# Two-tile TensorE loop, reading a staging tile that GpSimd fills, in a pairwise-interaction kernel

**Trace summary.** The page is one execution under the profiler, slowest core; times in us unless marked ns, Lnnn a source line. Parts: engine busy times, 40 slices in busy tenths (PEclk is TensorE's granted clock), DMA queues, the critical chain, the costliest instruction groups (busy, mean ns, idle before and its releaser), DMA issues.

```text
span 147.5 us, 5826 instructions
## 1 busy us (share of the span) xinstructions
PE 124.9 (85%) x2584; PEld 115.3 (78%) x2584; DVE 74.3 (50%) x179; ACT 69.7 (47%) x152; POOL 8.2 (6%) x18
## 2 busy tenths in 40 slices
PE   0899594967587999999998999999998999999640
PEld 0898594956576899989997899999987999999540
DVE  4144634327163646656563663746556566563540
ACT  3153370633353715565647337375565265644420
POOL 3000000000000033000000060000000400000000
PEclk9999999999999999999999999999999999999998
DMA  5999999999999999999999999999999999999965
GB/s 143 398 436 440 417 424 417 432 431 357 427 424 427 409 430 418 424 426 436 424 416 431 420 420 424 414 436 420 435 420 427 420 416 389 417 410 420 431 265 199
DMA packets 6633, 59.63 MB, mean 404 GB/s; under 512 B 961, under 2 KB 1497, under 8 KB 2784
## 3 DMA queue, kind: packets, MB, share of 16 engines
q1 hardware_dynamic: 5712, 57.34, 93.4%
q0 software_dynamic: 912, 2.16, 3.9%
HBM read 28.31 MB, written 31.19 MB: 403 GB/s over the span
## 4 chain that ended last, share of the span: by engine, by line
PE 81%; issue 7%; ACT 3%; DVE 3%; DMA 2%; DVEq 0%
PE gram_ps L216 38%; PE tr_ps L192 35%; PE tr_ps L232 8%; DMA tile_x<-in_x_dram 2%; DVE pairs L316 2%; ACT gram L299 1%; ACT xT L270 1%; ACT gram L294 1%; DVE gram L282 0%; ACT gram L278 0%; DVEq L47 0%; DVEq L309 0%
## 5 line engine op out<-in xcount | busy, mean ns | idle before, releaser
L192 PE MATMUL tr_ps<-ident,tile_x 128*128 128x128 f32 x432 | 56.8, 285 | 9.1 <-issue 4.5
L216 PE MATMUL gram_ps<-xT 128*53 128x52 f32 x2048 | 57.9, 214 | 5.6 <-issue 5.5
L216 PEld LDWEIGHTS gram_ps<-xT 128*53 128x53 f32 x2048 | 53.5, 129 | 11.2 <-issue 10.8
L192 PEld LDWEIGHTS tr_ps<-ident,tile_x 128*128 128x128 f32 x432 | 49.3, 146 | 11.4 <-issue 9.9
L270 ACT COPY xT<-tr_ps 128x512 f32<-128x512 f32 x64 | 39.3, 640 | 38.6 <-PE tr_ps L192 38.0
L270 DVE COPY xT<-tr_ps 128x384 f32<-128x384 f32 x64 | 34.6, 558 | 37.5 <-PE tr_ps L192 35.0
L294 DVE COPY gram<-gram_ps 117x416 f32<-117x416 f32 x16 | 9.5, 592 | 22.3 <-PE gram_ps L216 22.3
L299 DVE COPY gram<-gram_ps 26x416 f32<-26x416 f32 x32 | 18.7, 584 | 0.8
L294 ACT COPY gram<-gram_ps 117x416 f32<-117x416 f32 x15 | 7.6, 505 | 22.0 <-PE gram_ps L216 22.0
L232 PE MATMUL tr_ps<-ident,gram 117*128 117x117 f32 x104 | 14.0, 285 | 2.5 <-DVE gram L282 1.3
L232 PEld LDWEIGHTS tr_ps<-ident,gram 117*128 117x128 f32 x104 | 12.6, 207 | 4.0 <-DVE pairs L316 1.5
(11 more groups left out here) (5 smaller groups left out, 0.6 us busy)
## 6 DMA issues: line engine op xcount, KB each, us to landing
out_dram<-tile_x SPq DMA_DIRECT2D x16, 1728.0 KB, 34.4
tile_x<-in_x_dram SPq DMA_DIRECT2D x14, 1728.0 KB, 18.4
out_dram<-pairs POOLq DMA_DIRECT2D x3, 658.1 KB, 12.3
tile_x<-in_x_dram SPq DMA_DIRECT2D x3, 448.0 KB, 4.2
tile_x<-in_x_dram SPq DMA_DIRECT2D x1, 896.0 KB, 7.5
tile_x<-in_x_dram SPq DMA_DIRECT2D x1, 832.0 KB, 9.0
out_dram<-pairs SPq DMA_DIRECT2D x1, 702.0 KB, 4.3
tile_x<-in_x_dram SPq DMA_DIRECT2D x1, 384.0 KB, 5.7
```

What stands on the lines that cost most here:

```text
L192: last = nc.tensor.transpose(tr_ps[fill % 2][:, half, f - f0, :], tile_x[slot][:, f, :], ident[:])
L216: last = nc.tensor.matmul(gram_ps[g][HALF_ROW * h:HALF_ROW * h + half_rows, q, 0:half_cols], two.rearrange("p b f -> p (b f)")[:, 1:HALF * ...
```

**Timings so far.**

| what | value |
|---|---|
| time, median of 3 runs | 150.38 us (149.6 to 150.93) |
| the profiled execution: its own time, its span | 149.34 us, 147.5 us |
| TensorE matmul busy; weight load busy | 124.9 us (85%); 115.3 us (78%) |
| VectorE, ScalarE, GpSimd busy | 74.3 us, 69.7 us, 8.2 us |
| moved by DMA | 59.63 MB, mean 404 GB/s |
| DMA rate from 50 to 110 us; in the last two of 40 slices | 424 GB/s; 265 and 199 GB/s |
| instruction DMA, the larger queue | 6 packets, 0.10 MB |
| a load of one tile, a store of one tile, issue to landing (median) | 18.4 us, 34.4 us |
| chain that ended last | TensorE 81%, issue 7%, ScalarE 3%, VectorE 3%, DMA 2% |

**Task.**

```python
# r_embeddings: (2048, 27, 128) float32
interactions = jnp.einsum('bfd,bgd->bfg', embeddings, embeddings)
flat_interactions = interactions[:, _TRIU_I, _TRIU_J]   # 351 pairs f < g
flat_embeddings = embeddings.reshape(B, -1)              # 3456 values
return jnp.concatenate([flat_embeddings, flat_interactions], axis=1)
```

**Modification.** TensorE's loop body now holds two tiles, and the loop makes eight passes. It transposes each tile from 2 on out of one staging tile, which GpSimd fills from the slot by two copies (features 0 to 13, then 14 to 26); each copy signals `staged[h]` and waits until the tile before it has been transposed out of that half. Tiles 0 and 1 are transposed from their slots. A load into a slot waits for `staged` in place of the transposes. GpSimd's stores of the pairs go between the two copies of tiles 8, 12 and 14.

```diff
+        stage = sb("stage", [P, feats, dim])
...
-                    sp.wait_ge(tr_filled, filled(tr_fill(t, units - 1)))
+                    if t < 2:
+                        sp.wait_ge(tr_filled, filled(tr_fill(t, units - 1)))
+                    else:
+                        for h in range(2):
+                            sp.wait_ge(staged[h], t - 1)
                     sp.wait_ge(x_stored[t % slots], 16 * (t // slots + 1))
                     load(t + slots)
...
+            def stage_half(t, h):
+                wait_tile(pool, t, h)
+                if t >= 3:
+                    pool.wait_ge(tr_filled, filled(tr_fill(t - 1, per_half * (h + 1) - 1)))
+                f0, f1 = half_cut[h], half_cut[h + 1]
+                nc.gpsimd.tensor_copy(stage[:, f0:f1, :], tile_x[t % slots][:, f0:f1, :]).then_inc(staged[h], 1)
...
+            for t in range(2, tiles):
+                stage_half(t, 0)
+                for s, at in ((0, 8), (1, 12), (2, 14)):
+                    if t == at:
+                        store_super(s)
+                stage_half(t, 1)
...
+            def transpose_next(m, g, i, h):
+                pe.wait_ge(staged[g], SUPER * i + 2 * h + m)
+                transpose_half(stage, m, g, i, h)
...
-            with pe.Fori(0, rounds) as r:
-                with pe.Fori(0, 2) as p:
-                    i = r * 2 + p
-                    for m in range(SUPER):
+            with pe.Fori(0, supers) as i:
+                with pe.Fori(0, SUPER // 2) as h:
+                    for m in range(2):
                         for g in range(gram_units):
-                            with pe.If(p == 0):
-                                transpose_next(m + 1, m, g, r, i)
-                            with pe.Else():
-                                if m + 1 < SUPER:
-                                    transpose_next(SUPER + m + 1, m, g, r, i)
-                                else:
-                                    with pe.If(r == 0):
-                                        transpose_next(0, m, g, r, i)
+                            if m == 0:
+                                with pe.If(i * 2 + h == 0):
+                                    pe.wait_ge(tile1_half[g], 16)
+                                    transpose_half(tile_x[1], m, g, i, h)
+                                with pe.Else():
+                                    transpose_next(m, g, i, h)
+                            else:
+                                with pe.If(i * 2 + h != 2 * supers - 1):
+                                    transpose_next(m, g, i, h)
                             if m == 0 and g == 0:
-                                with pe.If(i == 0):
-                                    for s in range(2):
-                                        pe.sem_inc(tr_copied[s], 2 * units // 2)
-                                with pe.Else():
-                                    turn(units + 2, i, i - 1)
-                            gram_products(m, g, i)
+                                with pe.If(h == 0):
+                                    with pe.If(i == 0):
+                                        for s in range(2):
+                                            pe.sem_inc(tr_copied[s], 2 * units // 2)
+                                    with pe.Else():
+                                        turn(units + 2, fills * i, SUPER * i)
+                            gram_products(m, g, i, h)
```

More of the change, by code:

```diff
@@ L66, in build @@
         tile0_part = [sem(f"tile0_part{u}") for u in range(units)]
-        tile1_half = sem("tile1_half")
+        tile1_half = [sem(f"tile1_half{h}") for h in range(2)]
         x_loaded = [sem(f"x_loaded{s}") for s in range(slots)]
+        staged = [sem(f"staged{h}") for h in range(2)]
         x_stored = [sem(f"x_stored{s}") for s in range(slots)]
@@ L106, in rows, with wait_tile @@
             return ap[bass.ds(t * P, P)]
+        def wait_tile(eng, t, h):
+            if t == 0:
+                for u in range(per_half * h, per_half * (h + 1)):
+                    eng.wait_ge(tile0_part[u], 16)
+            elif t == 1:
+                eng.wait_ge(tile1_half[h], 16)
+            else:
+                eng.wait_ge(x_loaded[t % slots], 16 * (t // slots + (1 if t % slots > 1 else 0)))
         def pairs_out(s):
@@ L117, in load, with wait_loaded @@
                 sp.dma_start(tile_x[t % slots][:], rows(x, t)).then_inc(x_loaded[t % slots], 16)
+            def wait_loaded(t):
+                wait_tile(sp, t, 0)
+                if t < 2:
+                    wait_tile(sp, t, 1)
             def store(t):
-                if t == 0:
-                    for u in range(units):
-                        sp.wait_ge(tile0_part[u], 16)
-                else:
-                    sp.wait_ge(x_loaded[t % slots], 16 * (t // slots) + (0 if t % slots == 0 else 16))
-                    if t == 1:
-                        sp.wait_ge(tile1_half, 16)
+                wait_loaded(t)
                 dst = rows(out, t)[:, 0:flat].rearrange("p (f d) -> p f d", f=feats)
@@ L132, in _ @@
                 sp.dma_start(tile_x[0][:, f0:f1, :], x[0:P, f0:f1, :]).then_inc(tile0_part[u], 16)
-            for h, landed in enumerate((x_loaded[1], tile1_half)):
+            for h in range(2):
                 f0, f1 = half_cut[h], half_cut[h + 1]
-                sp.dma_start(tile_x[1][:, f0:f1, :], x[P:2 * P, f0:f1, :]).then_inc(landed, 16)
+                sp.dma_start(tile_x[1][:, f0:f1, :], x[P:2 * P, f0:f1, :]).then_inc(tile1_half[h], 16)
             for t in range(2, slots):
@@ L138, in _ @@
             for t0 in range(0, tiles - slots, SUPER):
-                for t in range(t0, t0 + SUPER):
+                run = range(t0, t0 + SUPER)
+                for t in run:
                     store(t)
-                for t in range(t0, t0 + SUPER):
-                    sp.wait_ge(tr_filled, filled(tr_fill(t, units - 1)))
+                for t in run:
+                    if t < 2:
+                        sp.wait_ge(tr_filled, filled(tr_fill(t, units - 1)))
+                    else:
+                        for h in range(2):
+                            sp.wait_ge(staged[h], t - 1)
                     sp.wait_ge(x_stored[t % slots], 16 * (t // slots + 1))
@@ L172, in _, with store_super @@
             most = P - P // 16
-            for s in range(supers - 1):
+            def stage_half(t, h):
[4 more added lines that the diff above has]
+                nc.gpsimd.tensor_copy(stage[:, f0:f1, :], tile_x[t % slots][:, f0:f1, :]).then_inc(staged[h], 1)
+            def store_super(s):
                 steer(2 * s, FIRST_ENGINE)
@@ L179, in _, with wait_slot_free, transpose_unit, transpose_half @@
                 store_pairs(s, most, P)
+            for t in range(2, tiles):
[4 more added lines that the diff above has]
+                stage_half(t, 1)
         @block.tensor
         def _(pe):
-            def wait_slot_free(fill, i=0):
-                pe.wait_ge(tr_copied[fill % 2], fills * i + 2 * (fill // 2))
-            def transpose_unit(slot, u, fill, i=0):
+            def wait_slot_free(fill, before=0):
+                pe.wait_ge(tr_copied[fill % 2], before + 2 * (fill // 2))
+            def transpose_unit(src, u, fill, before=0):
                 if fill >= 2:
-                    wait_slot_free(fill, i)
+                    wait_slot_free(fill, before)
                 for half, (f0, f1) in enumerate(halves(u)):
                     for f in range(f0, f1):
-                        last = nc.tensor.transpose(tr_ps[fill % 2][:, half, f - f0, :], tile_x[slot][:, f, :], ident[:])
+                        last = nc.tensor.transpose(tr_ps[fill % 2][:, half, f - f0, :], src[:, f, :], ident[:])
                 last.then_inc(tr_filled, 1)
[L195 to L201, removed]
-                for u in (2 * g, 2 * g + 1):
-                    transpose_unit(slot, u, units + pass_fill(m, u), i)
-            def gram_products(m, g, i):
+            def transpose_half(src, m, g, i, h):
+                for u in (2 * g, 2 * g + 1):
+                    later = 12 if m == 0 and g == 0 else 8
+                    transpose_unit(src, u, units + pass_fill(m, u), fills * i + later * h)
+            def transpose_next(m, g, i, h):
+                pe.wait_ge(staged[g], SUPER * i + 2 * h + m)
+                transpose_half(stage, m, g, i, h)
+            def gram_products(m, g, i, h):
                 if g == 0:
@@ L209, in gram_products @@
                         fill = (units + pass_fill(m - 1, u)) if m > 0 else u
-                        pe.wait_ge(tr_copied[fill % 2], fills * i + 2 * (fill // 2 + 1))
-                pe.wait_ge(gram_copied[g], SUPER * i + m + 1)
+                        pe.wait_ge(tr_copied[fill % 2], fills * i + (8 if m > 0 else 12) * h + 2 * (fill // 2 + 1))
+                pe.wait_ge(gram_copied[g], SUPER * i + 2 * h + m + 1)
                 for q in range(gram_unit):
                     b0 = (g * gram_unit + q) * GROUP
```

(56 more changed lines are left out.)

**Forecast.** The prediction took TensorE's chain and the DMA to run almost level as bounds. About 4.5 us of stall regained against 2.5 us of added passes moved TensorE's end about 2 us earlier, giving 148.6 us, range 146.3 to 154.

**After the run.** New time over old: 1.0069, so slower.

| | before | after |
|---|---|---|
| time, median of 22 runs each | 149.95 us | 150.94 us |
| ratio, after to before | | 1.0069, 95% interval 1.0047 to 1.0091 |
| profiled execution: its own time, its span | 149.34, 147.5 us | 151.51, 149.7 us |
| SyncE issues the last pairs' store | 142.66 us | 140.73 us |
| that store has landed | 147.0 us | 149.1 us |

The kernel became slower by 0.7%, although TensorE and the copies behind it were done 1.9 us earlier. The landings are read from the semaphore events of the DMAs: the time at which the last of the 16 DMA engines reported.

A forecast was written before the change was run, and what follows sets the result against it.

The forecast's parts named there:

- TensorE's stall on its first pass through the code: TensorE's issue between 10 and 50 us: 8.8 us of stall, read as first-time code fetch; about half, 4.5 us, expected back.
- the added loop passes: TensorE's loop: eight passes instead of four, four more jumps at 0.64 us each, expected to cost about 2.5 us.
- TensorE would be done some 2 us earlier: End of TensorE's chain, at the last pairs' store's issue: forward by about 2 us, from 142.66 to 140.7 us.
- half a tile's copy: GpSimd's filling of half a staging tile: 2 to 3 us expected for 1792 elements, hidden within 3.3 us.
- The slower case of the prediction: GpSimd's copies at 2.25 ns an element, 7.8 us a tile, set the pace: about 164 us; any slower outcome had chance 0.22.
- an earlier end of TensorE brings the end forward: Kernel's end: TensorE's end about 2 us earlier was taken to shorten the kernel, to 148.6 us.
- idle DMA that an earlier last store could fill: DMA after 140 us: 1.7 MB could take 4 us instead of 7.4, so at most 3.4 us could be gained.
- the DMA moves the same bytes: DMA over the whole kernel: same bytes after the change, at 424 GB/s nearly throughout; no added DMA time counted.

**Why the prediction was wrong.**

It said 148.6 us, a gain of about 1%; the kernel became 0.7% slower (ratio 1.0069, interval 1.0047 to 1.0091).

**TensorE: its end came as forecast, but not term by term.** The prediction took TensorE's stall on its first pass through the code, 8.8 us, to fall by half with half the code, priced the added loop passes at 2.5 us and forecast that TensorE would be done some 2 us earlier. SyncE issued the last pairs' store at 140.73 us instead of 142.66: 1.9 us. That code was being fetched, as the prediction read it, the trace bears out: each of the five stalls of the old first pass, 1.07 to 2.39 us long, ended 1.3 to 1.5 us after the end of one of the six 16 KB packets of the instruction DMA, and the new kernel had three such packets. But that the sum fits so well is in part luck. Of the 4.3 us of issue left between 10 and 50 us, 1.4 us are two passes of the loop, so at most 2.9 us are left of the stall, and more came back than forecast. Against that, about 1.6 us were lost to the clock, which the prediction didn't have: 14 transposes at half of it took 2.95 us instead of 1.68, and 64 products 2.04 us instead of 1.71. TensorE's lead was 3.9 us after the first four tiles, and passes of 0.48 and 0.84 us wore it down to 1.9 us.

**GpSimd: hidden, as forecast, and quicker.** 2 to 3 us were expected for half a tile's copy and 3.3 us allowed (3.4 us by the durations that the prediction adds up). It took 1.69 us. The slower case of the prediction, in which GpSimd sets the pace at 164 us, did not occur.

**The step that failed: that an earlier end of TensorE brings the end forward.** The prediction saw the DMA rate fall to 265 and 199 GB/s in the last two slices, took that for idle DMA that an earlier last store could fill, and counted up to 3.4 us. Some engines did stand idle there (the DMA share was 0.40 from 142 to 144 us), but not the one that ends last. The tiles' last store was done on the first engine at 141.6 us but on the last one only at 145.0 us, and the last pairs' store, issued at 142.66 us, landed 2.0 us behind it, at 147.0 us. In all eight kernels profiled that distance is 1.9 to 2.0 us, the time of the store's own packets on one engine, with the issue anywhere from 139.8 to 145.5 us. With the change made and only the pairs' stores put back to their old times, TensorE was done 2.9 us earlier than before and the ratio was 0.9998 (0.9977 to 1.0019): the whole lead is worth nothing that can be measured. Nor was there much to spare the other way: the first engine reported the old last store 3.7 us after its issue, at 146.4 us, 0.6 us before the last one did.

**What it left out, the main cause of the outcome: the pairs' stores moved.** The change puts GpSimd's stores of the pairs between its copies, which made two of them start at 65.5 and 98.4 us instead of 54.2 and 85.2. The prediction wrote that the DMA moves the same bytes and treated its time as fixed. The bytes stayed at 59.6 MB, but their packets took 146.05 us of each engine's time instead of 144.25, and the last tile store landed at 147.1 us instead of 145.0. In the old kernel, with nothing changed but that two of these stores were held back to about those times, the packets took 146.10 us and the ratio was 1.0156 (1.0081 to 1.0231). Holding back only the second gave 1.0113 (1.0069 to 1.0157). In the changed kernel with the stores put back, the packets took 144.13 us and the loss was gone (0.9998).

**What it was not.** The two-tile loop and the staging tile stayed in that last kernel, so they cost nothing that can be measured. GpSimd's copies, added to the old kernel with nobody reading them, left it at 1.0016 (0.9972 to 1.0060) with 144.38 us of packets. The Trainium skill (page "SBUF — State Buffer", section "SBUF: two separate sides") says that engines and DMAs reach SBUF by different ports, so that a compute instruction can't slow a DMA; by that rule the copies cost the DMA nothing, and the measured 144.38 beside 144.25 us agrees.

**What stays open.** Why the same packets take longer at other times. The loss doesn't grow with the delay: in the changed kernel with two stores moved two tiles earlier, to 48.4 and 80.2 us, the ratio was 1.0218 (1.0147 to 1.0288); there a tile's load landed 4 us late and the last tile store was done on the first engine at 141.8 and on the last at 149.0 us. And with only the second store held back, the loss came after that store had landed, when the third, unmoved one ran beside the tiles' stores (394 instead of 412 GB/s between 110 and 130 us). The packets' mean times in the traces show one pattern. In the old kernel two pairs' stores ran beside the tiles' loads: their 4,212-byte packets took 167 and 168 ns, and the tiles' packets beside them 519 and 520 ns. The third ran beside the tiles' stores, and there it was 193 and 540 ns. In all eight kernels the pairs' stores that ran about half their time or more beside loads had 164 to 173 ns, and those that ran two thirds of it or more beside stores 184 to 231 ns. The first of the stores that the change moved went from the one group to the other (189 ns). So the direction of the tiles' traffic is a candidate, but no run tested it by itself, and it isn't the whole: in the changed kernel the tiles' packets took 548 to 551 ns between 82 and 94 us, with no such packet of the pairs under way. Whether memory, the arbitration between the two queues or the drift of the engines against each other does this was not tried.

**What to carry to other kernels.**

Where the DMA is busy throughout, look for the landing of the last transfer on the last of its engines, and ask what stands in front of it there, before counting a compute engine's lead as a gain; a falling average rate at the end says that some of the DMA engines are done, not that the last one is. A change that puts waits or work into a queue which also issues DMAs moves those DMAs, and that is a change of its own: here its price, 0.7 to 2.2%, was larger than the effect of everything that the edit did to the compute engines. To price such an edit, put the moved DMAs back at their old times with the rest left as it is.

**What the runs showed of the hardware.**

- The time of the DMA's packets depended on when a second queue's transfers came. With GpSimd's 2.16 MB near their old times the packets took 144.13 to 144.38 us of each engine's time; with one or two of its three large stores shifted by 5 to 13 us, 145.25 to 146.10 us. The 474 packets of 4,212 bytes took 176 ns on average before and 193 ns after; the 3,840 tile packets of 13,824 bytes 526 and 531 ns.
- Code that TensorE ran for the first time came in packets of 16 KB, each about 1 us long, beside a DMA that was busy throughout. The five stalls that came with it in the kernel before, 1.07 to 2.39 us, ended 1.3 to 1.5 us after such a packet had ended. No such packet came after 50 us.
- TensorE's granted clock fell to half, 1.2 GHz, from about 21 to 24 us, behind a stall of 2.39 us; from 18 to 20 us the engine had been busy for 0.23 us. In the changed kernel with the pairs' stores put back, the engine was busy for 1.08 us in those 2 us, and the clock stayed at full speed there.
- GpSimd's copy of 128 x 1792 float32 within SBUF took 1.69 us, 0.94 ns for each element of a row. The Trainium skill (page "GPSIMD Engine Reference", section "Engine selection") says that GpSimd's elementwise instructions with one input run at roughly line rate. This copy agrees as far as this kernel has anything to compare: VectorE's 128 x 384 copies out of PSUM took 558 ns, 1.45 ns an element. A scale taken from the 128 x 128 select of the kernel before, 288 ns or 2.25 ns an element, was 2.4 times too slow; with the copies cut to one feature, 128 x 128, each took 0.29 us as well, so by these two copies some 0.18 us of each is a fixed cost (an estimate).
